# Four-layer model on eight cores: the last layer's constants, gate, maxima and output product, and the normalization of each core's own rows

**Profiler page.** One profiled execution on the slowest core, in us unless ns is written; L12 is line 12 of the kernel. 1 busy time (PEld: TensorE's weight loads), 2 busy tenths in 40 slices (PEclk: granted clock), 3 DMA queues, 4 the chain that ended last, 5 costly groups with the idle time before them and its releaser, 6 DMA issues. The chain is left out here.

```text
span 914.8 us, 13439 instructions; the slowest of 8 cores (904.6 to 914.8 us)
## 1 busy us (share of the span) xinstructions
PE 826.0 (90%) x4415; PEld 609.5 (67%) x4415; DVE 637.2 (70%) x1401; ACT 438.9 (48%) x949; POOL 441.7 (48%) x436
## 2 busy tenths in 40 slices
PE   4889999997989999999999999999896789988975
PEld 3655556675757877787787787778674666655564
DVE  4667979665769696786959778695676265658656
ACT  3435445543355563655547465554554134426434
POOL 1245646655766465575556656553404241315331
PEclk9889999998989999999999999999897979989997
DMA  5623443301632414223222422332100764452010
GB/s 155 207 91 107 126 117 100 121 24 38 185 109 63 115 49 125 82 73 94 89 84 79 127 81 64 99 93 69 47 1 16 229 228 159 131 174 71 1 36 12
DMA packets 45991, 88.44 MB, mean 97 GB/s; under 512 B 7009, under 2 KB 7777, under 8 KB 45826
## 3 DMA queue, kind: packets, MB, share of 16 engines
q1 hardware_dynamic: 40578, 74.56, 27.2%
q10 hardware_dynamic: 5344, 13.01, 4.9%
HBM read 77.66 MB, written 12.91 MB: 99 GB/s over the span
## 5 line engine op out<-in xcount | busy, mean ns | idle before, releaser
L2121 POOL TENSOR_TENSOR mix_pieces_low<-ring,mix_pieces_high 128x512 fp32r<-128x512 f32 x109 | 142.4, 1328 | 91.2 <-ACT mix_pieces_high L2117 91.2
L2117 ACT ACTIVATE mix_pieces_high<-ring 128x512 fp32r<-128x512 f32 x109 | 64.4, 619 | 49.6 <-PE banks L112 21.6
L110 PE MATMUL banks<-xnT_high,mix_pieces_high 128*128 128x512 f32 x192 | 83.9, 437 | 0.8 <-DVE ret_rope_b L2718 0.8
L2697 DVE SCALAR_TENSOR_TENSOR ret_dec<-ret_rows,mix_lw,ret_limit 128x128 f32<-128x128 f32 x128 | 79.4, 678 | 0.1
L111 PE MATMUL banks<-xnT_low,mix_pieces_high 128*128 128x512 f32 x192 | 76.4, 398 | 0.0
L112 PE MATMUL banks<-xnT_high,mix_pieces_low 128*128 128x512 f32 x192 | 76.3, 398 | 0.0
L2619 POOL TENSOR_TENSOR mix_qT<-ret_rope_a,ret_rope_b 128x512 f32<-128x512 f32 x32 | 44.4, 1387 | 56.9 <-DVE ret_rope_b L2718 42.1
L1756 DVE TENSOR_REDUCE l_mcol<-banks 128x2 fp32r<-128x1024 f32 (+1 forms) x64 | 49.8, 811 | 31.0 <-PE banks L1463 30.9
L869 ACT ACTIVATE l_probs<-banks 128x1024 f32<-128x1024 f32 (+1 forms) x48 | 41.9, 878 | 57.5 <-PE banks L733 57.5
L628 POOL TENSOR_TENSOR mixed<-mixed,l_acted 128x512 f32<-128x512 f32 x28 | 36.9, 1317 | 64.0 <-ACT l_acted L853 64.0
L973 DVE CUSTOM_DVE_ANT_0 banks<-banks,l_later 128x512 f32<-128x512 f32 (+3 forms) x128 | 59.1, 517 | 5.1 <-PE banks L717 4.7
(11 more groups left out here) (370 smaller groups left out, 2248.4 us busy)
## 6 DMA issues: line engine op xcount, KB each, us to landing
l_qp<-l_q SPq DMA_DIRECT2D x32, 256.0 KB, 4.6
ring<-in_l_wo SPq DMA_DIRECT2D x32, 256.0 KB, 2.8
ret_rows<-decay_rows SPq DMA_DIRECT2D x32, 256.0 KB, 3.8
ring<-in_l_gw SPq DMA_DIRECT2D x32, 256.0 KB, 3.1
ring<-in_l_q SPq DMA_DIRECT2D x29, 256.0 KB, 2.9
mix_we_raw<-in_l_we ACTq DMA_DIRECT2D x14, 512.0 KB, 4.9
l_q<-l_qh SPq DMA_DIRECT2D x16, 256.0 KB
l_kp<-l_k SPq DMA_DIRECT2D x16, 256.0 KB, 3.3
```

Of the source, the lines that this page charges most:

```text
L110: pe.matmul(out, lh, rh, start=(start and c == 0), stop=False)
L2117: act.activation(self.wh[:, slot, :], self.raw(i), ACT.Copy).then_inc(self.w_high, 1)
L2121: pool.tensor_tensor(self.wl[:, slot, :], self.raw(i), f32(self.wh[:, slot, :]), ALU.subtract).then_inc(self.w_low, 1)
L2697: last = dve.scalar_tensor_tensor(out=dec[:, s % 2, h, :], in0=rows[:, s % ROWS, h, :], scalar=lw[:, t, c:c + 1], in1=limit[:, :], op0=ALU ...
```

**Old kernel.**

| what | before |
|---|---|
| median of 3 runs | 930.52 us (916.97 to 970.28) |
| the profiled execution's own time | 916.52 us |
| its span, slowest core (2) | 914.8 us |
| spans of the 8 cores | 904.6 to 914.8 us |
| busy over the span: TensorE, VectorE, ScalarE, GpSimd | 90%, 70%, 48%, 48% |
| TensorE busy and granted clock, 870 to 880 us | 8.56 us, 1.00 |
| 880 to 890 us | 6.65 us, 1.00 |
| 890 to 900 us | 9.17 us, 0.83 |
| 900 to 914 us | 6.31 us, 0.76 |

**Reference program.**

```python
def _L3_attn_ref(x, Wqk_w, Wqk_b, Wv_w, Wv_b, Wo_w, Wo_b):
    qk = (x @ Wqk_w.T + Wqk_b).reshape(b, n, H, E, 2)      # H = E = 8, HEAD_DIM = 64
    q, k = qk[..., 0], qk[..., 1]                           # as (b, H, n, E)
    v = (x @ Wv_w.T + Wv_b).reshape(b, n, H, E)
    scores = jnp.einsum('bhqd,bhkd->bhqk', q, k)
    attn = jax.nn.softmax(scores, axis=-1) / HEAD_DIM ** 0.5
    out = jnp.einsum('bhsl,bhlv->bhsv', attn, v)            # back to (b, n, H * E)
    return out @ Wo_w.T + Wo_b

def _L3_ffn_ref(x, kernel, scale):                          # kernel is 0 or 1, 512 x 512
    x_ei = jnp.concatenate([x_exc, -P / (1.0 - P) * x_inh], axis=-1)
    return scale * jnp.einsum('bsi,if->bsf', x_ei, kernel)

xn = _layernorm(x, axis=-1)                                 # x is (2, 512, 512)
s = _L3_attn_ref(xn, ...)
g = _silu(_L3_ffn_ref(xn, ...))
x = x + s * g
```

**Change tried.**

- The last layer's constants (`k8`, `ei`, `bias`, `head_of_row`, `sc`, `wo`, `bo`) are loaded in layer 2, three of them into slots of the ring of buffers that are free by then.
- At the end of layer 2 three roots stand ahead of the first high copy, and the exponential's table is loaded after the fourth root. The own rows are normalized by themselves: `sel` picks the mean and the inverse deviation of each own row, VectorE normalizes x of the own rows straight from PSUM, and four transposes turn them.
- In the last layer ScalarE, no longer VectorE, makes the gate's weights; the gate's product stands ahead of the keys' splits and the values' transposes; key and query splits are read from PSUM; half of the queries' spreading goes to GpSimd; the maximum is taken with its sign turned in one instruction; VectorE takes all eight maxima before it copies transposed probabilities; the output product is one fp32 matmul with no splits of `o` and `wo`.

```diff
+        self.k8 = core.ring[:, 3, :].bitcast(mybir.dt.uint8).rearrange("p (c n) -> p c n", c=KC)
+        self.wo, self.bo = core.ring[:, 0, :], core.ring[:, 1, :]
+        self.ei, self.bias = stage.sb("ei", [P, KC]), stage.sb("bias", [P, 2])
+        self.head_of_row, self.sc = stage.sb("head_of_row", [P, 8]), stage.sb("sc", [P, 1])
+        self.consts_in, self.out_in = stage.sem("last_consts_in"), stage.sem("last_out_in")
+    def load_ahead(self, sp):
+        ins = self.ins
+        sp.dma_start(self.k8, ins["l3_k"]).then_inc(self.consts_in, 16)
+        sp.dma_start(self.ei[:, :], ins["ei"]).then_inc(self.consts_in, 16)
+        sp.dma_start(self.bias[:, :], ins["l3_bias"]).then_inc(self.consts_in, 16)
+        sp.dma_start(self.head_of_row[:, :], ins["head_of_row"]).then_inc(self.consts_in, 16)
+        sp.dma_start(self.sc[:, :], ins["l3_scale"].partition_broadcast(P)).then_inc(self.consts_in, 16)
+        sp.dma_start(self.wo, ins["l3_wo"]).then_inc(self.out_in, 16)
+        sp.dma_start(self.bo, ins["l3_bo"].partition_broadcast(P)).then_inc(self.out_in, 16)
...
+        norm_chosen, norm_kept, own_norm = st.sem("norm_chosen"), st.sem("norm_kept"), st.sb("own_norm", [P, 2])
...
+                    sp.wait_ge(w_low, 2 * G - 1)
+                    sp.wait_ge(*low_of(1))
+                    last_weights.load_ahead(sp)
...
-            def turn_own(t):
+            def choose_norm():
+                pe.wait_ge(norm_of.scaled, NT)
+                for t in range(NT):
+                    last = pe.matmul(ps[:, PV_BANK, 0:2], sel[:, t, :], core.mv[:, t, :], start=(t == 0), stop=(t == NT - 1))
+                last.then_inc(norm_chosen, 1)
+            def turn_own():
+                pe.wait_ge(xo_ready, 1)
                 for c in range(KC):
-                    last = pe.matmul(ps[:, XO_BANK, c * P:(c + 1) * P], norm_of.xn[:, t, c * P:(c + 1) * P], sel[:, t, :],
-                                     start=(t == c == 0), stop=(t == NT - 1 and c == KC - 1), skip_group_check=True)
-                if t == NT - 1:
-                    last.then_inc(xo_turned, 1)
+                    last = pe.transpose(ps[:, XO_BANK, c * P:(c + 1) * P], norm_of.xn[:, 0, c * P:(c + 1) * P],
+                                        core.ident[:, :])
+                last.then_inc(xo_turned, 1)
...
-            for t in range(NT - 1):
-                norm_of.turn(pe, t)
-                turn_own(t)
+            norm_of.turn(pe, 0)
             choose_own(2)
-            norm_of.turn(pe, NT - 1)
-            turn_own(NT - 1)
+            norm_of.turn(pe, 1)
             choose_own(3)
+            choose_norm()
+            norm_of.turn(pe, 2)
+            norm_of.turn(pe, 3)
+            turn_own()
...
-            norm_of.root(act, 0)
-            norm_of.root(act, 1)
+            for t in range(3):
+                norm_of.root(act, t)
             norm_of.high(act, 0)
-            norm_of.root(act, 2)
-            norm_of.high(act, 1)
             norm_of.root(act, 3)
-            norm_of.high(act, 2)
-            norm_of.high(act, 3)
+            act.preload_act_table_set("exp_and_others")
+            for t in range(1, NT):
+                norm_of.high(act, t)
             act.wait_ge(xo_turned, 1)
             act.activation(xoh[:, :, :], ps[:, XO_BANK, :].rearrange("p (c n) -> p c n", c=KC), ACT.Copy).then_inc(xo_high, 1)
-            act.wait_ge(x_chosen, 1)
-            act.activation(x_own[:, :], ps[:, own_bank, :], ACT.Copy).then_inc(x_kept, 1)
...
+            dve.wait_ge(norm_chosen, 1)
+            dve.tensor_copy(own_norm[:, :], ps[:, PV_BANK, 0:2]).then_inc(norm_kept, 1)
+            dve.wait_ge(norm_kept, 1)
+            dve.wait_ge(x_chosen, 1)
+            dve.wait_ge(norm_of.turned, 1)
+            dve.tensor_scalar(norm_of.xn[:, 0, :], ps[:, own_bank, :], own_norm[:, 0:1], own_norm[:, 1:2], ALU.subtract,
+                              ALU.mult).then_inc(xo_ready, 1)
...
-        Q_BANK, KV_BANK, V_BANK, GATE_BANK = 0, 1, 2, 3
+        Q_BANK, KV_BANK, V_BANK, GATE_BANK = 1, 2, 2, 3
         ORDER = [(i + 4) % H for i in range(H)]
         O_BANK = ORDER[0]
+        OUT_BANK = 6
...
-            sp.dma_start(bias[:, :], ins["l3_bias"]).then_inc(consts_in, 16)
-            sp.dma_start(head_of_row[:, :], ins["head_of_row"]).then_inc(consts_in, 16)
-            sp.dma_start(k8[:, :, :], ins["l3_k"]).then_inc(gate_in, 16)
-            sp.dma_start(ei[:, :], ins["ei"]).then_inc(gate_in, 16)
-            sp.dma_start(sc[:, :], ins["l3_scale"].partition_broadcast(P)).then_inc(gate_in, 16)
-            sp.dma_start(wo[:, :], ins["l3_wo"]).then_inc(wo_in, 16)
-            sp.dma_start(bo[:, :], ins["l3_bo"].partition_broadcast(P)).then_inc(wo_in, 16)
...
+            def gate(c):
+                pe.wait_ge(wg_made, c + 1)
+                pe.matmul(ps[:, GATE_BANK, :], xoh[:, c, :], wg[:, c, :], start=(c == 0), stop=False)
+                last = pe.matmul(ps[:, GATE_BANK, :], xol[:, c, :], wg[:, c, :], start=False, stop=(c == KC - 1))
+                if c == KC - 1:
+                    last.then_inc(gate_done, 1)
+            def score(i):
+                h = ORDER[i]
+                pe.wait_ge(q_ready[i // 4], 1)
+                pe.matmul(ps[:, h, :], qm[:, h, :], kh[:, :], start=True, stop=False)
+                if i == 0:
+                    pe.wait_ge(k_ready, 1)
+                pe.matmul(ps[:, h, :], qm[:, h, :], kl[:, :], start=False, stop=True).then_inc(scored, 1)
...
-            pe.wait_ge(wg_made, 2)
             for c in range(KC):
-                pe.matmul(ps[:, GATE_BANK, :], xoh[:, c, :], wg[:, c, :], start=(c == 0), stop=False)
-                last = pe.matmul(ps[:, GATE_BANK, :], xol[:, c, :], wg[:, c, :], start=False, stop=(c == KC - 1))
-            last.then_inc(gate_done, 1)
+                gate(c)
+            pe.wait_ge(k_high, 1)
+            pe.wait_ge(k_doubled, 1)
+            pe.wait_ge(cleared, 2)
+            for i in range(4):
+                score(i)
             pe.wait_ge(kv_full, 1)
+            pe.wait_ge(cleared, 3)
             for t in range(NT):
                 last = pe.transpose(ps[:, V_BANK, t * P:(t + 1) * P], kv[:, t * P:(t + 1) * P], core.ident[:, :])
             last.then_inc(v_turned, 1)
-            pe.wait_ge(k_high, 1)
-            pe.wait_ge(k_doubled, 1)
-            pe.wait_ge(cleared, 3)
-            for i, h in enumerate(ORDER):
-                if h == Q_BANK:
-                    pe.wait_ge(q_two, 2)
-                if h == GATE_BANK:
-                    pe.wait_ge(f_done, 1)
-                if h == V_BANK:
-                    pe.wait_ge(v_kept, 1)
-                pe.wait_ge(q_ready, i // 4 + 1)
-                pe.matmul(ps[:, h, :], qm[:, h, :], kh[:, :], start=True, stop=False)
-                if i == 0:
-                    pe.wait_ge(k_ready, 1)
-                pe.matmul(ps[:, h, :], qm[:, h, :], kl[:, :], start=False, stop=True).then_inc(scored, 1)
...
+            pe.wait_ge(x_kept, 1)
+            score(ORDER.index(own_bank))
+            pe.wait_ge(q_two, 2)
+            score(ORDER.index(Q_BANK))
+            turn(0)
+            turn(1)
+            pe.wait_ge(v_kept, 1)
+            score(ORDER.index(V_BANK))
+            pe.wait_ge(f_done, 1)
+            score(ORDER.index(GATE_BANK))
+            for i in range(2, H - 1):
+                turn(i)
+            weigh(0)
+            turn(H - 1)
             weigh(1)
-            pe.wait_ge(o_low, 1)
-            pe.wait_ge(wo_split, 2)
-            product(pe, ps[:, 6, :], [(oh[:, :], ol[:, :])], [(woh[:, :], wol[:, :])]).then_inc(out_done, 1)
+            pe.wait_ge(weights.out_in, 32)
+            pe.wait_ge(normed, 1)
+            pe.matmul(ps[:, OUT_BANK, :], o[:, :], wo, start=True, stop=True).then_inc(out_done, 1)
...
+            def cast_gate(c):
+                act.activation(wg[:, c, :], k8[:, c, :], ACT.Copy, scale=ei[:, c:c + 1]).then_inc(wg_made, 1)
+            act.wait_ge(x_chosen, 1)
+            act.activation(x_own[:, :], ps[:, own_bank, :], ACT.Copy).then_inc(x_kept, 1)
+            act.wait_ge(weights.consts_in, 80)
+            cast_gate(0)
             act.wait_ge(q_projected, 1)
             act.activation(qh[:, :], ps[:, Q_BANK, 0:OWN], ACT.Identity, bias=bias[:, 0:1]).then_inc(q_high, 1)
             act.wait_ge(q_high, 1)
             act.activation(q2[0:HD, :], f32(qh[0:HD, :]), ACT.Copy).then_inc(q_two, 1)
+            for c in range(1, KC):
+                cast_gate(c)
             act.wait_ge(kv_projected, 1)
-            act.activation(kv[:, :], ps[:, KV_BANK, :], ACT.Identity, bias=bias[:, 1:2]).then_inc(kv_full, 1)
-            act.wait_ge(kv_full, 1)
-            act.activation(kh[0:HD, :], kv[0:HD, :], ACT.Copy).then_inc(k_high, 1)
-            act.wait_ge(wo_in, 32)
-            act.activation(woh[:, :], wo[:, :], ACT.Copy).then_inc(wo_split, 1)
```

(142 more changed lines are left out.)

**Effect.** Run time went down by 0.64%.

The kernel after takes 912.19 us (median of 28 runs), the kernel before 916.5 us (28 runs). The ratio is 0.9936, 95% interval 0.9917 to 0.9956: about 5.9 us less (4.0 to 7.6), within 2%. The ratio is taken over the fast runs alone, while the medians also hold slow ones, in which the cores of a die show a lower granted clock, so the medians lie only 4.3 us apart.

A forecast was written before the change was run, and what follows sets the result against it. The prediction took a serial chain at the end, last normalization then short attention, as the bound; 2.5 + 4 + 1 + 0.7, about 8 us, came off 916.5, giving 909 us, range 904 to 921.

The forecast's parts named there:

- The end of layer 2: End of layer 2: chain starts about 1.4 us earlier, 32 small products become 4 transposes, less a serial step; net about 2.5 us saved.
- The last layer up to the first score: Last layer, first product to first score: 10.8 us falls to about 6.4 us with everything loaded; 4 us saved.
- the 32 small products that TensorE loses: End of layer 2: TensorE does 4 transposes in their place, counted within the net saving of about 2.5 us.
- The strongest way to the other side: TensorE at half clock from layer 2's end adds about 6 us; own rows' serial step eats 2.5 us; ends at 917.5.
- The gate at half clock in the kernel before: Last layer before the change: gate runs at half clock after its weights wait for a transfer; within the 4 us saving.
- First score to the last weighing: Last layer: eight maxima and one copy back to back, end of weighing 11.6 us after first score, not 12.6; 1 us saved.
- The output product: Last layer's end: single fp32 product drops a copy and a subtraction, 0.7 us saved; itself no shorter at half clock.

**Why the prediction was right in its outcome and wrong in one step.**

The main cause of the measured gain of 5.9 us (0.64%) is a shorter tail, from 40.7 to 34.7 us between the moment when the last tile of x is complete and the end. The largest of its parts that was taken back alone is that no load of constants stands ahead of the last layer's gate any more: with the constants loaded late again, the tail grew by 2.5 us. The tail would be shorter still, but TensorE's clock fell to half at the query and key products, which took 7.4 us instead of 4.4.

- **The number.** The forecast was 909 us, with a range of 904 to 921, within 2%; the kernel took 912.19 us. The parts were added up to about 8 us, and 5.9 were measured. That the number fell into the range shows little of the parts: the range was 17 us wide, and a gain of nothing (916.5) would have lain in it too.
- **The end of layer 2, forecast at 2.5 us: right in itself.** The statistics of the fourth tile no longer wait for a root behind a copy on ScalarE (0.12 us instead of 1.43 after x is complete), and x complete to the last layer's first product fell from 9.35 to 6.84 us: 1.4 us by the order of the roots and 1.1 us by the own rows normalized by themselves. What it cost in the next stage was named only as the way to the other side, and stood in the sum at nothing. The new end alone, in the kernel before, made the tail 1.7 us shorter.
- **The last layer up to the first score, 4 us: this step failed.** It took full speed for the query, key and gate products as given, "with everything loaded and no such idle time", about 6.4 us. Measured were 1.3 us of gain, from 10.37 to 9.08 us between the first product and the first score. On the one core whose clock stayed up it was 6.07 us, even a little less than forecast; on six others the granted clock was near half (0.53 on core 6 between 868 and 875 us), and a matmul of 512 columns took 0.43 us instead of 0.23. The eighth lay between (7.62 us). The prediction listed the 32 small products that TensorE loses as work saved. They were what had kept it busy: in the 4 us ahead of the last layer core 6 was busy 2.99 us before and 1.80 us after, and the wait directly ahead of the first product grew from 1.01 to 2.07 us.
- Three runs show it. With three spare matmuls behind the transposes of the own rows, TensorE was busy 3.41 of those 4 us; the query and key products took 4.38 us on all eight cores, and the tail was 33.0 us. With the own rows made by the 32 products again, it was 4.38 us on all cores too, the first score came 6.08 us after the first product, and the tail was 33.1 us. With only the new end of layer 2 in the kernel before, they took 5.9 to 7.4 us on all eight. So the end of layer 2 sets it, not the last layer's new start. In the four kernels of this case that have the new end of layer 2 without spare matmuls, 3 of 32 cores kept the full clock; in the kernel before and in the first two runs named here, all 24 did. The Trainium skill, page "TensorE: Matmul & The Clock Gate", section "What's actually happening", says that a gate passes the full 2.4 GHz or half of it, by how busy the array has been of late; the trace agrees in the two levels (0.23 and 0.43 us a matmul), and the lower one came after the stretch with less work.
- **The strongest way to the other side** that the prediction named was TensorE at half clock from the end of layer 2, +6 us, with the 2.5 us of layer 2 eaten up. Half of it came true: +3 us, in the query and key products alone; the gate and the scores ran at full speed, and the 2.5 us up to the first product were not eaten.
- **The gate at half clock in the kernel before**, which the prediction gave as one of two reasons for the late first score, was there on five of eight cores (3.2 to 3.6 us for the gate's product instead of 2.1), but little hung on it: on the other three the first score came only 0.4 us sooner, because VectorE's 2.40 us of spreading and the key splits stood behind the same transfer.
- **First score to the last weighing, 1 us: right, a little small.** It fell from 12.95 to 11.39 us, 1.6 us. With VectorE's copies put back between the maxima it was 12.5 us, so their order alone is worth 1.1 us.
- **The output product, 0.7 us: over-sized.** The wait for it fell from 3.12 to 2.67 us, 0.45. The copy and the subtraction are gone (2.14 us to its start became 1.57), but the fp32 product itself takes 1.10 us against 0.97 for the three split ones at full clock. At a granted clock of 0.50 it takes 2.05 us (two cores of the run with the 32 products) against 1.65 (three cores of the kernel before). The steps sum to 2.5 + 1.3 + 1.6 + 0.45 = 5.85 us. The Trainium skill, page "FP8 and Floating Point Precision", section "TensorE Precision Notes", gives true fp32 four passes through the array; three split products against four passes agrees with 0.97 against 1.10 us in direction.

What stays open: whether the wait of 2.07 us itself or the small amount of work around it lowers the clock. With the spare matmuls ahead of the transposes instead of behind them, the wait was 1.75 us; of the six cores that came in at full clock five kept it, and one fell to 0.54. Nor is it known why core 2 of the kernel after kept its clock with the same work (1.82 busy us in 4) as the others. No run has the order of the roots or the fp32 output product alone, and none has the early constants in the kernel before.

**What to carry to other kernels.**

Work that is taken off TensorE just ahead of a stretch in which TensorE is the chain can cost more than it saves: look at the granted clock of the next stage, on every core, before counting a removed matmul as a gain. Here the new way to normalize the own rows saved 1.1 us ahead of the last layer and cost 3.0 us in its first products. In a short stage at the end, look first at what waits for a transfer that could have been issued earlier (here 62 to 65 us earlier), and let the engine that the chain waits for do its steps of the chain in a row, with its other work behind them (here the eight maxima ahead of the copies, 1.1 us).

**What the runs showed of the hardware that was not expected.**

- In one execution of the kernel after, the same 24 query and key matmuls had three lengths on different cores: 4.37, 5.92 and 7.35 to 7.53 us. Both kernels with more TensorE work ahead of them, by spare matmuls or by the 32 products, had 4.37 or 4.38 us on all eight.
- The 24 matmuls that took 7.4 us were preceded by just 2.07 us without TensorE work; in the kernel before, a wait of 1.01 us at the same place did nothing.
- The seven loads, issued at 803 to 806 us on core 6 while layer 2 ran, left no mark that can be seen in a stretch that scatters by some 10 us between cores, and nothing of the last layer waited for them.
